# A vision transformer tower on one core: where the router's weights are centred, and six more small products between TensorE's steps

## The edit

GpSimd makes `centre` early, between two half variances of the first normalisation, and no longer after `residual(5)`. The router's weights are loaded with the first half repeated as a third, so that the two halves in both orders are contiguous, and `centre_router` becomes two products of 16 columns into bank 7, in place of four of 8 columns into bank 6; it moves behind the transposed weights of pair 4 and the values of pair 3. Six filler products are added, and some waits of TensorE's list move. The second normalisation is left on GpSimd.

```diff
@@ tile and bank @@
-        rws = sb("rws", [128, 2, E])
+        rws = sb("rws", [128, 3, E])
-        CENTRE_COL = 256
+        CENTRE_BANK = 7
@@ GpSimd's list @@
             half_variance(2, 0)
+            centring()
             half_variance(3, 0)
...
             residual(5)
-            centring()
             half_variance(0, 1)
@@ ScalarE, take_centred @@
-                                     bank[T_BANK[1][0]][:, CENTRE_COL:CENTRE_COL + 2 * E],
+                                     bank[CENTRE_BANK][:, 0:2 * E],
@@ TensorE @@
-            def keep_warm(n):
-
-                pe.wait_ge(yt_done, PAIRS)
+            def keep_warm(n, free):
+
                 for _ in range(n):
-                    mm(bank[Y_BANK][:, 0:128], ident, ident)
+                    mm(bank[free][:, 0:128], ident, ident)
...
                 pe.wait_ge(centre_ready, 1)
                 pe.wait_ge(in_rw, 16)
-                for c in range(2):
-                    out_ = bank[T_BANK[1][0]][:, CENTRE_COL + c * E:CENTRE_COL + c * E + E]
-                    mm(out_, centre[:], rws[:, c, :], True, False)
-                    last = mm(out_, spread[:], rws[:, 1 - c, :], False, True)
-                last.then_inc(centre_ps, 1)
+                out_ = bank[CENTRE_BANK][:, 0:2 * E]
+                mm(out_, centre[:], rws[:, 0:2, :].rearrange("p c e -> p (c e)"), True, False)
+                mm(out_, spread[:], rws[:, 1:3, :].rearrange("p c e -> p (c e)"), False, True).then_inc(centre_ps, 1)
@@ TensorE's list @@
             transpose_rows(0, 1)
-            centre_router()
+            pe.wait_ge(yt_done, 3)
+            keep_warm(1, Y_BANK)
             transpose_weights(4)
             weigh_values(3)
+            pe.wait_ge(h_done[1], 2)
+            centre_router()
             scores(7)
             transpose_weights(5)
+            pe.wait_ge(km_act, 20)
+            keep_warm(1, O_BANK[3])
             weigh_values(4)
-            pe.wait_ge(h_done[1], 2)
+            keep_warm(2, O_BANK[3])
+            pe.wait_ge(rwc_done, 1)
             attention_out(2)
             route(0)
             weigh_values(5)
             transpose_weights(6)
             pe.wait_ge(h_done[1], 3)
             transpose_rows(1, 1)
-            pe.wait_ge(km_act, 20)
             attention_out(3)
             weigh_values(6)
-            pe.wait_ge(rwc_done, 1)
+            pe.wait_ge(xnt_done[1], 1)
             transpose_rows(2, 1)
...
             attention_out(5)
             route(4)
+            pe.wait_ge(yt_done, PAIRS)
+            keep_warm(2, Y_BANK)
             pe.wait_ge(h_done[1], 6)
             transpose_rows(5, 1)
             spread_router(0)
             route(5)
-            keep_warm(5)
+            keep_warm(5, Y_BANK)
             spread_router(1)
-            keep_warm(3)
+            keep_warm(3, Y_BANK)
@@ host @@
-    rw = a(L0_ffn_router_w).T.reshape(2, 128, E).transpose(1, 0, 2)
+    rw = a(L0_ffn_router_w).T.reshape(2, 128, E).transpose(1, 0, 2)[:, (0, 1, 0), :]
```

## The program it belongs to

```python
h = tok(x, W_lin, b_lin, class_token, position_embeddings)        # 16 x 37 x 256
h = concatenate([cls_tok, h], axis=1)                             # 16 x 38 x 256
h = h + attn(layernorm(h), Wq, Wk, Wv, Wu, bu)                    # causal, 16 heads of 16
h = h + ffn(layernorm(h), router_w, w1, b1, w2, b2)

def ffn(x, ...):
    scores = softmax(einsum('bsd,ed->bse', x, router_w), axis=-1)
    gate_vals, sel_idx = top_k(swapaxes(scores, 1, 2), 10)        # each expert picks 10 tokens of each picture
    tokens = x[b_idx, sel_idx]
    y = gelu(tokens @ w1[e] + b1[e]) @ w2[e] + b2[e]
    return zeros_like(x).at[b_idx, sel_idx].add(y * gate_vals[..., None])
```

## Baseline

| what | before |
|---|---|
| median of 3 runs | 167.4 us (165.8 to 169.08) |
| profiled execution | 168.51 us, span 166.5 us |
| TensorE matmul busy | 153.6 us (92%) |
| VectorE, ScalarE, GpSimd busy | 67.0, 61.0, 36.0 us |
| mean granted TensorE clock | 0.888 of full speed |

### Its profile

The page is one execution under the profiler, slowest core; times in us unless marked ns, Lnnn a source line. Parts: engine busy times, 40 slices in busy tenths (PEclk is TensorE's granted clock), DMA queues, the critical chain, the costliest instruction groups (busy, mean ns, idle before and its releaser), DMA issues.

```text
span 166.5 us, 3449 instructions
## 1 busy us (share of the span) xinstructions
PE 153.6 (92%) x1364; PEld 133.5 (80%) x1364; DVE 67.0 (40%) x205; ACT 61.0 (37%) x170; POOL 36.0 (22%) x54
## 2 busy tenths in 40 slices
PE   7899999999689998989899999999999999999960
PEld 4666776667568786877799999999989999999940
DVE  1046889999494335763213111111136310202260
ACT  0312556976463334102475061514222134240120
POOL 8124217853643634503300000000000000000000
PEclk9999999999755555556999999999999999999996
DMA  5999535015307970000015076665842000000022
GB/s 154 290 400 392 237 97 201 13 37 159 133 9 260 423 333 10 2 0 2 0 16 240 0 254 254 220 283 165 343 140 112 0 6 0 0 0 0 4 69 80
DMA packets 7201, 22.22 MB, mean 133 GB/s; under 512 B 1061, under 2 KB 4497, under 8 KB 5137
## 3 DMA queue, kind: packets, MB, share of 16 engines
q1 hardware_dynamic: 6096, 20.62, 33.7%
q10 hardware_dynamic: 1088, 1.38, 2.5%
HBM read 20.75 MB, written 0.62 MB: 128 GB/s over the span
## 4 chain that ended last, share of the span: by engine, by line
PE 77%; DVE 6%; issue 4%; DMA 4%; POOL 2%; ACT 2%; ACTq 1%; POOLq 0%
PE psum L987 77%; DMA front<-fr_dram 4%; DVE hb L966 2%; ACT lex L472 1%; POOL hb L318 1%; POOL pr L324 1%; ACT L581 1%; DVE pr L665 0%; POOL xv L311 0%; ACTq L395 0%; DVE xn L642 0%; DVE tokT L793 0%; DVE h L612 0%; POOL centre L331 0%; DVE h L607 0%
## 5 line engine op out<-in xcount | busy, mean ns | idle before, releaser
L581 ACT ACTIVATE km<-psum,b1s 128x160 f32<-128x160 f32 x64 | 24.9, 395 | 40.3 <-PE psum L987 34.2
L987 PE MATMUL psum<-tokT,w1s 128*128 128x160 f32 x256 | 38.0, 300 | 0.9 <-DVE tokT L793 0.7
L987 PEld LDWEIGHTS psum<-tokT,w1s 128*128 128x128 f32 x256 | 35.5, 190 | 1.4 <-issue 0.9
L987 PE MATMUL psum<-km,w2s 128*128 128x160 f32 x256 | 35.9, 299 | 0.0
L987 PEld LDWEIGHTS psum<-km,w2s 128*128 128x128 f32 x256 | 35.2, 190 | 0.1
L953 DVE TENSOR_SCALAR xps<-psum,b2s 128x120 f32<-128x120 f32 x16 | 5.5, 342 | 50.5 <-PE psum L987 50.5
L987 PE MATMUL psum<-front,xps 128*114 128x256 f32 (+1 forms) x60 | 15.4, 384 | 0.0
L324 POOL TENSOR_TENSOR pr<-pr,wrec 128x608 f32<-128x608 f32 x8 | 9.7, 1208 | 10.3 <-DVE wrec L679 10.2
L987 PEld LDWEIGHTS psum<-front,xps 128*114 128x114 f32 (+1 forms) x60 | 9.1, 165 | 2.5 <-issue 0.7
L987 PE MATMUL psum<-wc,yT 128*114 128x256 f32 (+1 forms) x24 | 10.1, 563 | 0.5 <-ACT yT L454 0.5
L423 ACT ACTIVATE xnT<-psum 128x228 f32<-128x228 f32 (+1 forms) x12 | 4.0, 337 | 9.8 <-PE psum L987 9.7
(11 more groups left out here) (103 smaller groups left out, 195.1 us busy)
## 6 DMA issues: line engine op xcount, KB each, us to landing
w1s<-w_dram SPq DMA_DIRECT2D x8, 1024.0 KB, 6.8
w2s<-w_dram SPq DMA_DIRECT2D x8, 1024.0 KB, 5.1
xps<-xp_dram SPq DMA_DIRECT2D x3, 342.0 KB, 7.7
vz<-xv SPq DMA_DIRECT2D x32, 19.0 KB
front<-fr_dram ACTq DMA_DIRECT2D x3, 185.0 KB, 5.8
front<-fr_dram SPq DMA_DIRECT2D x3, 185.0 KB, 4.4
xps<-xp_dram SPq DMA_DIRECT2D x2, 228.0 KB, 8.9
out_dram<-hb SPq DMA_DIRECT2D x4, 114.0 KB
```

What stands on the lines that cost most here:

```text
L581: nc.scalar.activation(gT[:, e % 2, c, :], bank[F1_BANK[i % 4]][:, 0:SLOTS], ACT.Gelu, bias=b1s[:, e * NH + c:e * NH + c + 1]).then_inc(ge ...
L987: return nc.tensor.matmul(out_, lhsT, rhs, start=start, stop=stop, **kw)
```

## Expected

TensorE at half its clock was taken to bound the kernel where the change acts: 167.4 us less 1.4 for the pause, less 16 for the clock, plus 4 for waits and fillers, is 154.0 us, 8 in 10 between 149.5 and 165.

## On the chip

Faster: a run takes 6.3% less time than it did.

The changed kernel took 156.84 us (median of 4 runs, 155.75 to 160.34) against 167.6 us before (165.8 to 169.08). The ratio is 0.937, with a 95% interval of 0.9218 to 0.9522: faster, by about 6%. The profiled execution took 160.34 us, with a span of 158.3 us and a mean granted clock of 0.958; the other three had 0.976 to 0.996 and took 157.9, 155.78 and 155.75 us.

A forecast was written before the change was run, and what follows sets the result against it.

The forecast's parts named there:

- The pause of 1.35 us is the likeliest trigger: TensorE's wait for GpSimd's centring matrix in the second norm likeliest triggers half clock from 44 to 78 us; its removal gives 1.4 us.
- If the clock holds, 16 us of matmul time go, and 3 to 4 come back: From 44 to 78 us, matmul work shrinks to about 16 us; waits give back 3 us, 4 with fillers.
- The 32 us that were halved: Matmul work in the half-clock stretch from 44 to 78 us, 5.29 + 14.00 + 12.67 us, expected to shrink to about 16.
- A drop in the router's tail would cost some 5 us: A faster TensorE runs into more waits, above all in the router's tail; a clock drop there gives about 158 us.
- Fillers at half clock may make it slower: Clock falls near 44 us anyway; six fillers of 0.5 us each stand on the path: about 170 us; chance of slower 0.07.

## Looking back

### Why the prediction was right, and where it was mis-sized

**The main cause.** The change is faster because TensorE spends less time at half its clock between the attention and the experts. In the profiled run before, the granted clock was 0.50 from 44 to 78 us, the lower of its two levels (1.2 against 2.4 GHz), though matmuls filled 94% of that time. In the profiled run after, it was at half only from about 59.5 to 70 us, and in the fastest runs hardly at all: 155.75 us at a mean clock of 0.996. Time follows clock in every kernel measured: before, 164.1 to 169.5 us at 0.934 to 0.887; changed, 160.34 us at 0.958, 157.9 at 0.976 and 155.75 at 0.996. A kernel in which the old pause was merely filled with idle products, so that nothing was made earlier, took 167.34 us at 0.898 and 160.71 us at 0.958: the clock is the loss, not the late start. The late start has a price too, but a small one: at nearly equal clocks the kernel with the matrix made early and nothing else took 159.74 us (0.947) and 165.13 us (0.897), and the one with the pause filled 162.12 us (0.949) and 167.34 us (0.898), 2.2 to 2.4 us more. By estimate that leaves the clock about 8 of the 10.8 us.

The Trainium skill ("TensorE: Matmul & The Clock Gate", What's actually happening) says that the clock has these two levels and follows how busy the engine has lately been. The levels agree: this case's stretches read 1.00 or 0.50, with other means only where a stretch spans a change. The rest agrees in part only: before, the clock stayed at 0.50 while matmuls filled 14.00 of 14.00 us from 50 to 64 us, so busy time as the profile counts it does not decide alone. The same section says that the watching does not start afresh with the kernel, so the point at which the clock rises after a start varies between runs. No trace here shows such a rise, since the clock reads 1.00 from the first two microseconds on; but the place of the fall does vary, and two traces of the changed kernel have the clock at half from about 59.5 to 69.8 us and from about 61.0 to 67.9 us.

**"The pause of 1.35 us is the likeliest trigger": half right.** Making the matrix early, with no filler added, won 8.2 us (159.56 against 167.78 us), and putting the pause back into the changed kernel cost 5.2 us (162.03 against 156.84 us). But the clock also fell where there was no such pause: with the pause filled it fell 2.5 us later, and in the changed kernel without its six fillers near 46 us, behind single waits of at most 0.51 us, for a median of 161.85 us. And with the pause put back it fell at about 45.6 us, nearly 3 us behind the pause's end. So the pause is not needed for a fall, and small waits can be followed by one. That the waits add up is a reading which fits these runs; no run shows it, and which wait trips the clock in a given run stays open. The early matrix and the fillers overlap: either alone took 2.4 to 3.7% off the time of the runs compared, both together 4.9 to 6.3%.

**"If the clock holds, 16 us of matmul time go, and 3 to 4 come back": the mis-sized step.** With the clock held throughout (the changed kernel with ten more fillers in the router's tail) the experts started 12.05 us earlier than before, at 68.88 in place of 80.93 us, and the span was 12.0 us shorter, where the sum of the prediction had 13.4. Both terms were too large, and they partly cancelled. The busy time of matmuls fell from 153.6 to 144.1 us; without the idle products, which take 4.1 us in the timeline before and 6.8 us there, that is 149.5 to 137.3 us, so the work shrank by about 12 us and not by 16. Waits and idle products, apart from the pause, then took back about 1.5 us in place of 4. So the sum came out nearer than its terms, which is luck. It also took what the profiled run lost (168.51 us) from the median (167.4 us): 168.51 less 12.0 is 156.5 us, what the kernel with the clock held took.

The 16 was too large for two reasons. The 32 us that were halved held two blocks of idle products that the kernel before already had, of 2.48 and 1.65 us, which stand in waits. And not all products get faster with the clock. Two lines of TensorE's timeline before, at half clock, weighed values and transposed weights of one pair:

```profile
51.70 0.75 PE L987 MATMUL psum<-pT,vz 76*32 76x38 f32 x32
52.38 0.75 PE L987 MATMUL psum<-const,pr 38*76 38x38 f32 x16
```

and the same two steps after, at full clock:

```profile
47.65 0.72 PE L988 MATMUL psum<-pT,vz 76*32 76x38 f32 x32
48.30 0.50 PE L988 MATMUL psum<-const,pr 38*76 38x38 f32 x16
```

The products of 38 columns on 32 output rows take 0.72 us against 0.75, the transposes 0.50 against 0.75; the long ones come close to half, such as the output projection, 1.09 us against 2.02.

So the middle, up to the last output projection (started at 54.39 in place of 62.51 us), gave 8.1 us with the clock held, the pause of 1.35 us included. The tail behind it, up to the experts, shrank from 18.4 to 14.5 us, by 3.9. Three lines of the tail before:

```profile
62.51 1.91 PE L987 MATMUL psum<-wc,yT 128*76 128x256 f32 x4
...
65.39 0.49 PE L987 MATMUL psum<-const,h 76*128 76x76 f32 x2 [0.57 <-DVE h L612]
...
70.14 0.46 PE L987 MATMUL psum<-const,zr 76*32 76x38 f32 x4 [0.26 <-DVE zr L718]
```

From the first of these lines to the last the tail took 7.63 us before and, with the clock held, 6.95 us (54.39 to 61.34 us): there a chain of short steps of VectorE and ScalarE decides when the products can start.

**"A drop in the router's tail would cost some 5 us": the mechanism was right.** Five of eight runs of the changed kernel took 157.8 to 160.34 us at mean clocks of 0.958 to 0.986, the other three 155.75 to 156.12 us at 0.996: 1.7 to 4.6 us. Two of the five were traced, and in both the clock fell in the tail. Once TensorE runs at full clock in the middle, it waits longer in the tail (1.10 and 1.46 us for VectorE, against 0.57 and 0.26 before), and the clock falls there instead. Fillers in just these two waits took the fall away: 156.15 to 156.56 us in all runs.

**"Fillers at half clock may make it slower": did not happen.** Where the clock did fall near 46 us with all six fillers in place, with the pause put back, the kernel took 160.03 to 164.05 us, below the kernel before; the clock was back near 56 us. At full clock fillers in waits cost little: with ten more of them the fastest run took 156.15 us, beside 156.12 us.

### What to carry to other kernels

Look for the first place where the granted clock falls, and add up TensorE's waits ahead of it, the small ones too: the price of a fall is not the length of the wait but the time at half clock that follows, here 34 us behind a wait of 1.35 us. Fill what cannot be removed with products nobody reads, and then look again, because here a TensorE at full clock waited longer in the next stage. When sizing a gain in clock, take out the products that nobody reads and halve only the long ones; here those of 38 columns shrank by 4% to a third, and the chains of other engines between them hardly at all. And take what a profiled run lost from the time of that same run.

### What the hardware showed that was not expected

- Half clock can hold on under load: in the kernel before, the clock stayed at 0.50 from 44 to 78 us with matmuls busy 14.00 of 14.00 us from 50 to 64 us. With the pause put back into the changed kernel, it came back at about 56 us after 10 us at half. What sets the return was not tried.
- Products of 38 columns on 32 output rows took nearly the same time at either clock, 0.75 us at half and 0.72 us at full for 32.
- Three times of eight the changed kernel ran with a mean clock of 0.996, five times with 0.958 to 0.986, with nothing in its code that differs.
